# Laying the additive mask for the row maxima on ScalarE in place of TensorE, in a fused cross-attention and expert kernel

## The chip, the cores and the metric

The kernel runs on one core of a Trainium2 chip. The metric is the device time of one execution in microseconds, the median of several runs. The engines are TensorE (PE; its weight loads are the rows PEld), VectorE (DVE), ScalarE (ACT), GpSimd (POOL) and SyncE (SP); PSUM is the memory that TensorE writes, in eight banks of 128 partitions by 512 float32 columns here.

## What is computed

Two residual blocks over 64 sequences of 128 tokens with 128 features. The first is a gated cross-attention of 16 heads of 8 features onto 77 context rows, with a mask over the context; the second a layer norm and a mixture of experts (one shared, eight routed, one chosen for each token). Cut to what matters here:

```python
product = jnp.einsum('bqhd,bkhd->bhqk', q, k)
product = jnp.where(mask == 0, jnp.float32(-1e+20), product)
product = product / jnp.float32(sqrt(hd))
score = jax.nn.softmax(product, axis=-1)
out = jnp.einsum('bhqv,bvhd->bqhd', score, v).reshape(b, q_len, d)
x = x + jnp.tanh(g_xattn[0]) * (out @ Wo.T + bo)
x = x + jnp.tanh(g_ffn[0]) * ffn(layernorm(x))
```

## The kernel before, in words

Each engine's program is written out by hand, in order, and waits for the others by semaphores; an engine's instructions run in the order in which they are written. After a short start (constants, first transposes) comes the **attention loop** of 64 steps (`t`), one sequence each, software-pipelined over three steps; then the **expert stage**, which works on pairs of token tiles sorted by expert.

In step `t` TensorE computes the scores of sequence `t` twice. Once with the queries on the partitions, for the row maxima only: banks 0 and 1, in two halves of eight heads (`scores(t, 0)`, `scores(t, 1)`, line 1202). Once with (head, key) pairs on the partitions, for the exponentials: banks 2 to 5 (`scores_of_pairs`, line 1219), one step later. The maxima must see the mask, so ahead of each `scores` half a product of the identity with `maskneg` (`put_mask`, line 1189, 128 x 308 columns, twice) opens the accumulation in banks 0 and 1, and the scores are added to it. VectorE reduces the two banks to eight negated maxima (`take_max`, line 640). Only then may the next half be written, into the same two banks.

GpSimd splits the maxima into three bfloat16 parts (`split_max`, lines 470 to 476), TensorE transposes them into bank 2 (`transpose_max`, line 1210), ScalarE copies them to `moving` (`copy_max`, line 1018), and TensorE adds them to the pair scores (`shift`, line 1232). ScalarE takes the exponentials (`exps`, line 1023, 104 x 768), TensorE weighs the values (`weigh`, line 1251), VectorE normalises (line 648), TensorE projects (`project`, line 1278).

Beside that each step has one piece of preparation for a later quad of four sequences, `misc(t)`, that goes by `t % 4`: 0, the keys (`project_keys`, line 1183); 1, the transposes of x (`transpose_x`, line 1172); 2, those of the context (`transpose_ctx`, line 1178); 3, those of the normalised result (`transpose_h`, line 1289). All write bank 6, and ScalarE copies it out in the same step: `copy_kp` (line 1012), `copy_xT` (1003), `copy_ctxT` (1007), `copy_h` (993).

The order on TensorE within step `t` is: mask and scores of half 0, pair scores of step `t - 1`, the transpose of its maxima, the projection of step `t - 3`, `misc(t)`, the mask of half 1, the shift of step `t - 1`, scores of half 1, pair scores, `weigh(t - 2)`, the other shift of `t - 1`. In nine late steps TensorE also transposes expert weights: in five of them between that first shift and the scores of half 1, in four within `misc`. On ScalarE it is:

```python
exps(t - 2, 0)
copy_max(t - 1)
copy_kp(q + 1)      # or copy_xT, copy_ctxT, copy_h, by t % 4
exps(t - 1, 1)
make_xn(q + 1, 1)   # or make_h, by t % 4
```

After that stand, in some steps, an exponential of the router's logits, the scaling of one expert's `w2n` and the copy of transposed weights.

Of the kernel before, what the change touches and what calls it, by code (L numbers as in the profile page):

```python
# [13 lines left out]
P = 128  # L14
B, SQ, D = 64, 128, 128
SK = 77
# [4 lines left out]
GR = P // G  # L21
GK = GH * SK
# [44 lines left out]
def ge(eng, sem, value):  # L67

    if not isinstance(value, int) or value > 0:
        eng.wait_ge(sem, value)  # L70


def build(nc, A):
    ctx = ExitStack()
    with ctx:
        def sb(name, shape, dt=FP32):
            return ctx.enter_context(nc.sbuf_tensor(name, shape, dt))

        def sem(name):
            return ctx.enter_context(nc.semaphore(name))  # L80

        PS = ctx.enter_context(nc.psum_tensor("PS", [P, 8, BANK], FP32))
# [12 lines left out]
        maskneg = sb("maskneg", [P, GH, SK], BF16)  # L95
# [46 lines left out]
        kbd = sb("kbd", [P, 2, QB, GH, SP])  # L142
# [89 lines left out]
        kp_psum, kp_copied, kbd_ready = sem("kp_psum"), sem("kp_copied"), sem("kbd_ready")  # L232
        maskpad_ready = sem("maskpad_ready")
        maskT_psum, maskT_copied = sem("maskT_psum"), sem("maskT_copied")
        scores_ready, max_ready = sem("scores_ready"), sem("max_ready")
        split_step, nm_split = sem("split_step"), sem("nm_split")
        nmT_psum, moving_ready = sem("nmT_psum"), sem("moving_ready")
        shifted, exp_done = sem("shifted"), sem("exp_done")
# [716 lines left out]
        def _(act):  # L955
# [14 lines left out]
            def make_xn(q, pair):  # L970

                if q in STATS_FOR and pair == 0:
                    act.wait_ge(stats_ready, STATS_FOR[q])
                if pair == 0:
                    ge(act, xT_psum, q)
                normalised(xn, QB * q + 2 * pair)
                ins = normalised(xn, QB * q + 2 * pair + 1)
                if pair == 1:
                    ins.then_inc(xn_ready, 1)

            def make_h(q, pair):

                if pair == 0:
                    act.wait_ge(root_step, 10 * q + 10)
                    ge(act, hT_psum, q)
                for b in (QB * q + 2 * pair, QB * q + 2 * pair + 1):
                    ins = nc.scalar.activation(hx[:, b % QB, :], X[:, b, 0:D], ACT.Identity, bias=X[:, b, D + 1:D + 2], scale=X[:, b, D:D + 1])
                if pair == 1:
                    ins.then_inc(h_ready, 1)

            def copy_h(q, bank=6):
                act.wait_ge(hT_psum, q + 1)
                nc.scalar.activation(hq[:], PS[:, bank, :], ACT.Identity,
                                     bias=beta[:], scale=gamma[:]).then_inc(hT_copied, 1)

            def copy_lgT(q):
                act.wait_ge(lgT_psum, q + 1)
                nc.scalar.copy(lgT[:], PS[:, 6, 0:P]).then_inc(lgT_copied, 1)

            def copy_xT(q):  # L1000
                act.wait_ge(xT_psum, q + 1)
                ge(act, shifted, 2 * QB * (q - 1))
                nc.scalar.copy(xT[:, q % 2], PS[:, 6, :]).then_inc(xT_copied, 1)

            def copy_ctxT(q):
                act.wait_ge(ctxT_psum, q + 1)
                nc.scalar.copy(ctxT[:], PS[:, 6, 0:QB * SK]).then_inc(ctxT_copied, 1)

            def copy_kp(q):
                act.wait_ge(kp_psum, q + 1)  # L1010
                ge(act, kbd_ready, QB * q)
                nc.scalar.copy(kp[:].rearrange("p j k -> p (j k)"), PS[:, 6, 0:QB * SK]).then_inc(kp_copied, 1)  # L1012

            def copy_max(b):

                act.wait_ge(nmT_psum, b + 1)
                ge(act, shifted, 2 * b)
                nc.scalar.copy(moving[0:PARTS * H, :], PS[0:PARTS * H, 2, 0:P]).then_inc(moving_ready, 1)

            def exps(b, u):  # L1020
                act.wait_ge(shifted, 2 * b + 2 - u)
                ge(act, pv_done, b - 1)
                nc.scalar.activation(PT[:, b % 2, 2 * u:2 * u + 2, :], PS[0:CR, 2 + 2 * u:4 + 2 * u, 0:CH * P], ACT.Exp,  # L1023
                                     scale=float(1.0 / np.sqrt(HD))).then_inc(exp_done, 1)
# [17 lines left out]
            def copy_wT(e):  # L1042

                act.wait_ge(wT_psum, e + 1)
                nc.scalar.copy(W1T[:, e], PS[:, 6, 0:F])
                nc.scalar.copy(W2T[:, e], PS[:, 6, F:2 * F]).then_inc(wT_copied, 1)
# [11 lines left out]
            for t in range(B + 1):  # L1058
                q, j = t // QB, t % QB
                if j == 0 and q >= 3:  # L1060
                    copy_lgT(q - 3)
                if t >= 2:
                    exps(t - 2, 0)
                if 1 <= t < B + 1:
                    copy_max(t - 1)
                if j == 0 and q + 1 < NQ:
                    copy_kp(q + 1)
                if j == 1 and q + 1 < NQ:
                    copy_xT(q + 1)
                if j == 2 and q + 2 < NQ:  # L1070
                    copy_ctxT(q + 2)
                if j == 3 and 2 <= q < NQ:
                    copy_h(q - 2)
                if t in WT_EARLY:
                    copy_wT(WT_EARLY[t])
                if 1 <= t < B + 1:
                    exps(t - 1, 1)
                if t == 4:
                    make_xn(2, 0)
                if j == 0 and q + 1 < NQ:  # L1080
                    make_xn(q + 1, 1)
                if t > 3 and j == 3 and q + 2 < NQ:
                    make_xn(q + 2, 0)
                if j in (1, 2) and q >= 2:
                    make_h(q - 2, j - 1)
                if j == 1 and q >= 3:
                    exp_logits(q - 3)
                if t - 1 in TERNARY_2_AT:
                    scale_w2(TERNARY_2_AT[t - 1])
                if t in WT_LATE:  # L1090
                    copy_wT(WT_LATE[t])
# [33 lines left out]

            first_experts = load_experts(0)
            exps(B - 1, 0)
            exp_logits(NQ - 3)
            make_h(NQ - 2, 0)
# [26 lines left out]
        def _(pe):  # L1156
# [28 lines left out]
            def put_mask(b, u):  # L1185

                ge(pe, max_ready, 2 * b + u)
                for v in range(2):
                    nc.tensor.matmul(PS[:, v, 0:GK], identb[:], maskneg[:].rearrange("p i k -> p (i k)"),  # L1189
                                     start=True, stop=False)  # L1190

            def scores(b, u):

                q, j = b // QB, b % QB
                if u == 0:
                    if j == 0:
                        pe.wait_ge(xT_copied, q + 1)
                    pe.wait_ge(kbd_ready, b + 1)
                for v in range(2):
                    g = 2 * u + v  # L1200
                    r = slice(g * GR, (g + 1) * GR)
                    ins = nc.tensor.matmul(PS[:, v, 0:GK].rearrange("p (i k) -> p i k", k=SK), xT[r, q % 2, j * P:(j + 1) * P],  # L1202
                                           kbd[r, q % 2, j, :, 0:SK], start=False, stop=True, tile_position=(g * GR, 0))
                ins.then_inc(scores_ready, 1)

            def transpose_max(b):
# [172 lines left out]
                                 start=True, stop=True).then_inc(wvo_psum, 1)  # L1379

            for t in range(B + 1):
                if t < B:
                    put_mask(t, 0)
                    scores(t, 0)
                if 1 <= t < B + 1:
                    scores_of_pairs(t - 1, 1)
                    transpose_max(t - 1)
                if t >= 3:
                    q, j = t // QB - 3, t % QB
                    project(t - 3, q if q >= 0 and j == 0 else None, q if q >= 0 and j == 2 else None)  # L1390
                misc(t)
                if t < B:
                    put_mask(t, 1)
                if 1 <= t < B + 1:
                    shift(t - 1, 1)
                if t in WT_LATE:
                    misc_free(t)
                    transpose_weights(WT_LATE[t])
                if t < B:
                    scores(t, 1)  # L1400
                if 1 <= t < B + 1:
                    scores_of_pairs(t - 1, 0)
                if t == 1:
                    project_values()
                if t == 0:
                    transpose_constants()
                if t == B:
                    shift(t - 1, 0)
                if 2 <= t < B + 2:
                    weigh(t - 2)  # L1410
                if t < B and t % QB == 3 and t >= 2 * QB:
                    logits_by_expert(t // QB - 2)
                if 1 <= t < B:
                    shift(t - 1, 0)
# [123 lines left out]
```

## Time and profile before

| what | before |
|---|---|
| median of 3 runs | 536.08 us (535.29 to 537.5) |
| span of the profiled execution, first to last instruction | 534.6 us |
| TensorE busy | 504.9 us, 94% of the span |
| VectorE busy | 431.4 us, 81% |
| GpSimd busy | 374.7 us, 70% |
| ScalarE busy | 318.0 us, 59% |
| mean granted clock of TensorE | 0.986 of full speed |

The profile is that of one execution; for it the span is given, and its own time, with what lies around the span, is not listed apart from the three runs. Busy time is the sum of an engine's instructions; matmuls overlap one another by a little in the record, so a stretch costs what lies from the start of one to the start of the next.

### The profile page before, as it was taken

The page shows a single profiled execution, that of the slowest core. Times are in us where ns is not written, and L with a number is a line of the kernel's source. Part 1 is how long each engine was busy: PE and PEld are TensorE (multiplying, and loading weights), DVE is VectorE, ACT ScalarE, POOL GpSimd, SP SyncE. Part 2 cuts the span into 40 slices and gives each one's busy share as a digit, 9 for nine tenths or more (in the row PEclk, how much of TensorE's full clock was granted, in tenths as well). Part 3 has the DMA queues.
Part 4 walks back from the last instruction along what each step waited for, and adds up shares of the span by engine and source line. Part 5 has one row for each costly group of instructions (what it writes and reads, how often), then busy time and mean ns, then how long its engine had stood idle before and what let it go on. Part 6 is the DMA issues. An engine that isn't in the chain of part 4 may idle for free.

```text
span 534.6 us, 21344 instructions
## 1 busy us (share of the span) xinstructions
PE 504.9 (94%) x8178; PEld 424.8 (79%) x8178; DVE 431.4 (81%) x1255; ACT 318.0 (59%) x713; POOL 374.7 (70%) x828
## 2 busy tenths in 40 slices
PE   7999999999999999999999999999989899999991
PEld 2578787788788888888888888787778799999990
DVE  6788889988888888887888676788887888898971
ACT  2535465556556555566666665554588777777770
POOL 6467887777686877878778676775745777666663
PEclk8999999999999999999999999999999999999997
DMA  6835041021220202112021120200140343222110
GB/s 158 223 106 150 18 135 52 13 62 33 68 59 26 65 25 77 37 47 65 26 78 41 31 65 13 65 14 18 48 112 34 92 122 98 76 77 77 38 40 10
DMA packets 53427, 34.66 MB, mean 65 GB/s; under 512 B 6002, under 2 KB 50750, under 8 KB 53328
## 3 DMA queue, kind: packets, MB, share of 16 engines
q1 hardware_dynamic: 48432, 24.72, 17.6%
q0 software_dynamic: 4320, 8.53, 4.5%
q8 instruction: 66, 1.08, 0.9%
q14 instruction: 33, 0.27, 0.2%
q10 hardware_dynamic: 576, 0.05, 0.1%
HBM read 24.16 MB, written 9.59 MB: 63 GB/s over the span
## 4 chain that ended last, share of the span: by engine, by line
PE 75%; DVE 14%; issue 3%; POOL 3%; ACT 2%; DMA 1%; POOLq 0%; ACTq 0%; DVEq 0%
PE PS L1251 14%; PE PS L1219 9%; PE PS L1202 8%; PE PS L1232 8%; PE PS L1189 5%; PE PS L1456 5%; PE PS L1460 5%; PE PS L1278 5%; PE PS L1444 3%; PE PS L1437 3%; DVE nm L640 3%; DVE rinv L648 2%; PE PS L1210 2%; PE PS L1183 1%; PE PS L1426 1%
## 5 line engine op out<-in xcount | busy, mean ns | idle before, releaser
L1023 ACT ACTIVATE shared<-PS 104x768 f32<-104x768 f32 x128 | 103.6, 809 | 68.6 <-PE PS L1232 68.4
L640 DVE TENSOR_REDUCE nm<-PS 128x8 f32<-128x616 f32 x128 | 101.9, 796 | 29.9 <-PE PS L1202 22.2
L1219 PE MATMUL PS<-xT,kbd 32*104 32x128 f32 x1536 | 115.8, 282 | 0.0
L1202 PE MATMUL PS<-kbd,xT 32*128 32x308 f32 x512 | 100.8, 470 | 0.0
L535 POOL DMA_INDIRECT out<-res,tin x71 | 74.9, 1055 | 34.0 <-DVE res L895 19.2
L1219 PEld LDWEIGHTS PS<-xT,kbd 32*104 32x104 f32 x1536 | 89.1, 164 | 0.1
L499 POOL DMA_INDIRECT rows<-X,pos_i x64 | 66.4, 1037 | 21.5 <-issue 8.2
L648 DVE RECIPROCAL rinv<-PS 128x128 f32<-128x128 f32 x64 | 61.2, 957 | 20.0 <-PE PS L1251 19.0
L1232 PEld LDWEIGHTS PS<-moving,pairsel 128*104 128x104 bf16 x768 | 55.8, 127 | 14.9 <-issue 12.3
L1232 PE MATMUL PS<-moving,pairsel 128*104 128x128 bf16 x768 | 66.3, 222 | 0.0
L1189 PE MATMUL PS<-maskneg,identb 128*128 128x308 bf16 x256 | 54.5, 295 | 2.2 <-DVE nm L640 2.0
L1202 PEld LDWEIGHTS PS<-kbd,xT 32*128 32x128 f32 x512 | 38.3, 183 | 21.7 <-issue 17.3
L1251 PE MATMUL PS<-shared,own 104*32 104x128 f32 x1536 | 55.2, 277 | 0.0
L1251 PE MATMUL PS<-shared,vm 104*32 104x128 f32 x1536 | 53.7, 273 | 0.0
L470 POOL CAST nm<-nm 128x16 bf16<-128x16 f32 x64 | 13.5, 211 | 56.5 <-DVE nm L640 56.4
L400 POOL TENSOR_TENSOR kbd<-kp,rowsel 128x308 f32<-128x308 f32 x64 | 44.8, 701 | 2.9 <-ACT kp L1012 2.3
L1456 PE MATMUL PS<-W2T,shared 128*128 128x128 f32 x284 | 45.2, 282 | 1.0 <-ACT shared L1116 1.0
L1251 PEld LDWEIGHTS PS<-shared,own 104*32 104x32 f32 x1536 | 38.0, 109 | 8.8 <-issue 0.2
L1460 PE MATMUL PS<-W2T,shared 128*128 x284 | 43.3, 275 | 0.0
L1251 PEld LDWEIGHTS PS<-shared,vm 104*32 104x32 f32 x1536 | 43.3, 110 | 0.0
L1116 ACT ACTIVATE shared<-PS,wabs 128x128 f32<-128x128 f32 x142 | 40.5, 377 | 0.0
L456 POOL TENSOR_TENSOR vm<-ctxq,own 104x192 f32<-104x192 f32 x64 | 38.3, 599 | 1.2
(224 smaller groups left out, 1052.5 us busy)
## 6 DMA issues: line engine op xcount, KB each, us to landing
ctxq<-in_ctx SPq DMA_DIRECT2D x32, 154.0 KB
tin<-rows SPq DMA_DIRECT2D x71, 66.0 KB, 2.0
X<-in_x SPq DMA_DIRECT2D x7, 512.0 KB, 6.8
ctxp<-in_ctx SPq DMA_DIRECT2D x16, 154.0 KB
ctxq<-in_ctx SPq DMA_DIRECT2D x16, 104.0 KB
ctxq<-in_ctx SPq DMA_DIRECT2D x16, 102.0 KB
out<-res,tin POOLq DMA_INDIRECT x71, 2.4
w2n<-in_ew SPq DMA_DIRECT2D x1, 1024.0 KB, 5.6
```

What stands on the lines that cost most here:

```text
L499: nc.gpsimd.indirect_dma_start(out=A["rows"][:, :], out_offset=row_of(pos_i[:, b:b + 1]), in_=X[:, b, :], in_offset=None).then_inc((sorted ...
L535: nc.gpsimd.indirect_dma_start(out=A["out"].rearrange("b q d -> (b q) d"), out_offset=row_of(tin[:, k, a, ROW - 1:ROW]), in_=res[:, k, a, ...
L640: nc.vector.tensor_reduce(nm[:, b % 2, 2 * u * GH:2 * (u + 1) * GH].rearrange("p (g i) -> p g i", g=2), PS[:, 0:2, 0:GK].rearrange("p g (i ...
L648: nc.vector.reciprocal(rinv[:], PS[:, bank, P:2 * P]).then_inc(rinv_done, 1)
L1023: nc.scalar.activation(PT[:, b % 2, 2 * u:2 * u + 2, :], PS[0:CR, 2 + 2 * u:4 + 2 * u, 0:CH * P], ACT.Exp, scale=float(1.0 / np.sqrt(HD))) ...
L1189: nc.tensor.matmul(PS[:, v, 0:GK], identb[:], maskneg[:].rearrange("p i k -> p (i k)"), start=True, stop=False)
L1202: ins = nc.tensor.matmul(PS[:, v, 0:GK].rearrange("p (i k) -> p i k", k=SK), xT[r, q % 2, j * P:(j + 1) * P], kbd[r, q % 2, j, :, 0:SK], s ...
L1219: nc.tensor.matmul(PS[0:CR, 2 + g, c * P:(c + 1) * P], kbd[r, q % 2, j].rearrange("p i k -> p (i k)")[:, c * CR:(c + 1) * CR], xT[r, q % 2 ...
L1232: ins = nc.tensor.matmul(PS[0:CR, 2 + g, c * P:(c + 1) * P], pairsel[:, g].rearrange("p i k -> p (i k)")[:, c * CR:(c + 1) * CR], moving[: ...
L1251: ins = nc.tensor.matmul(PS[g * GR:(g + 1) * GR, bank, col:col + P], w[:, c, :] if col else w[:, c, g, :], PT[:, b % 2, g, c * P:(c + 1) * ...
L1456: nc.tensor.matmul(PS[:, 4 + s, 2 * a * P:(2 * a + 1) * P], h1s[:, s, f, a * P:(a + 1) * P], W2T[:, E, f, :], start=f == 0, stop=f == FB - 1)
L1460: ins = nc.tensor.matmul(PS[:, 4 + s, (2 * a + 1) * P:(2 * a + 2) * P], h1r[:, s, a, f], W2T[:, bass.ds(e, 1), f, :].squeeze(1), start=f = ...
```

## The change

ScalarE gets a new instruction, `lay_mask(b, u)`: it waits until VectorE has taken the maxima of the half before (`max_ready`) and copies `maskneg` (bfloat16, 308 columns, read twice) into banks 0 and 1, 616 float32 columns in one instruction. TensorE's `scores` wait for that (`mask_laid`) and add to what lies in the banks. `put_mask` is called only in the first step, for its two halves; so 126 of 128 pairs of mask products go, and 126 copies come.

```diff
+            def lay_mask(b, u):
+
+                act.wait_ge(max_ready, 2 * b + u)
+                nc.scalar.copy(PS[:, 0:2, 0:GK], maskneg[:].rearrange("p i k -> p (i k)").unsqueeze(1).broadcast_to([P, 2, GK])).then_inc(mask_laid, 1)
+
...
                 if t in WT_EARLY:
                     copy_wT(WT_EARLY[t])
+                if 1 <= t < B:
+                    lay_mask(t, 1)
                 if 1 <= t < B + 1:
                     exps(t - 1, 1)
...
+                if t + 1 < B:
+                    lay_mask(t + 1, 0)
                 if j == 1 and q >= 3:
                     exp_logits(q - 3)
...
                     pe.wait_ge(kbd_ready, b + 1)
+                ge(pe, mask_laid, 2 * b - 1 + u if b > 0 else 0)
...
             for t in range(B + 1):
+                if t == 0:
+                    put_mask(t, 0)
                 if t < B:
-                    put_mask(t, 0)
                     scores(t, 0)
...
                 misc(t)
-                if t < B:
+                if t == 0:
                     put_mask(t, 1)
                 if 1 <= t < B + 1:
                     shift(t - 1, 1)
```

The matmuls of `put_mask` and `scores` also get `skip_group_check=True`, which changes no instruction. Line numbers below 1018 stay; `exps` is line 1028 in the changed kernel, `shift` 1243, `scores` 1212, and line 1023 there is the mask copy.

On ScalarE, one step with a context copy (`t % 4` is 2), from the copy of the maxima to the next step's exponentials, before:

```order
L1018 CAST moving<-PS 48x128 [waits shifted,nmT_psum]
L1007 COPY ctxT<-PS 128x308 [waits ctxT_psum]
L1023 ACTIVATE shared<-PS 104x768 [waits pv_done,shifted]
L987 ACTIVATE hx<-X 128x128 x2
L1056 ACTIVATE w2n<-w2n,wabs 128x256 [waits quantised]
L1023 ACTIVATE shared<-PS 104x768 [waits pv_done,shifted]
```

The same step in the changed kernel:

```order
L1018 CAST moving<-PS 48x128 [waits shifted,nmT_psum]
L1007 COPY ctxT<-PS 128x308 [waits ctxT_psum]
L1023 CAST PS<-maskneg 128x2x308 [waits max_ready]
L1028 ACTIVATE shared<-PS 104x768 [waits pv_done,shifted]
L987 ACTIVATE hx<-X 128x128 x2
L1023 CAST PS<-maskneg 128x2x308 [waits max_ready]
L1061 ACTIVATE w2n<-w2n,wabs 128x256 [waits quantised]
L1028 ACTIVATE shared<-PS 104x768 [waits pv_done,shifted]
```

The first mask copy stands behind the copy of `misc` and ahead of the exponentials, the second behind the step's normalisation.

On TensorE, the middle of such a step, from `misc` (the context's transposes) to the scores of half 1, before:

```order
L1178 MATMUL PS<-ident,ctxp 128x77 [waits ctxp_in1,xT_copied]
L1178 MATMUL PS<-ident,ctxp 128x77 x3
L1189 MATMUL PS<-maskneg,identb 128x308 [waits max_ready]
L1189 MATMUL PS<-maskneg,identb 128x308
L1232 MATMUL PS<-moving,pairsel 104x128 [waits moving_ready]
L1232 MATMUL PS<-moving,pairsel 104x128 x5
L1202 MATMUL PS<-kbd,xT 128x308 x2
```

And in the changed kernel:

```order
L1187 MATMUL PS<-ident,ctxp 128x77 [waits ctxp_in0,xT_copied]
L1187 MATMUL PS<-ident,ctxp 128x77 x3
L1243 MATMUL PS<-moving,pairsel 104x128 [waits moving_ready]
L1243 MATMUL PS<-moving,pairsel 104x128 x5
L1212 MATMUL PS<-kbd,xT 128x308 [waits mask_laid]
L1212 MATMUL PS<-kbd,xT 128x308
```

The two mask products are gone, and the scores, which waited for nothing there, wait for the mask copy.

## Rows read from the trace of the kernel before

**Rows 1.** The page, part 4: the chain of waits, share of the span by engine.

```profile
PE 75%; DVE 14%; issue 3%; POOL 3%; ACT 2%; DMA 1%; POOLq 0%; ACTq 0%; DVEq 0%
```

**Rows 2.** Windows: busy us of PE, PEld, DVE, ACT, POOL; clock, DMA share, GB/s.

```profile
200.00:250.00 50.00, 50.00 (x957) 41.40 (x949) 41.62 (x107) 30.11 (x61) 39.23 (x94) 1.00 0.20 58
```

**Rows 3.** Timeline of step 41 (x transposes): start us, us, engine, line, operation.

```profile
246.88 0.54 PE L1232 MATMUL PS<-moving,pairsel 128*104 128x128 bf16 x6
247.25 0.42 PE L1189 MATMUL PS<-maskneg,identb 128*128 128x308 bf16 x2
247.45 0.81 ACT L1023 ACTIVATE shared<-PS 104x768 f32<-104x768 f32 x1 [0.79 <-PE PS L1232]
...
247.61 0.53 PE L1202 MATMUL PS<-kbd,xT 32*128 32x308 f32 x2
...
248.44 0.80 DVE L640 TENSOR_REDUCE nm<-PS 128x8 f32<-128x616 f32 x1
...
248.45 0.24 PE L1210 MATMUL PS<-identb,nm 128*48 128x128 bf16 x1
...
248.94 0.60 PE L1172 MATMUL PS<-ident,xn 128*128 128x128 f32 x4
...
249.38 0.42 PE L1189 MATMUL PS<-maskneg,identb 128*128 128x308 bf16 x2
...
249.58 0.58 ACT L1003 COPY xT<-PS 128x512 f32<-128x512 f32 x1 [0.60 <-PE PS L1172]
249.64 0.50 PE L1232 MATMUL PS<-moving,pairsel 128*104 128x128 bf16 x6
...
250.07 0.53 PE L1202 MATMUL PS<-kbd,xT 32*128 32x308 f32 x2
...
252.37 0.54 PE L1232 MATMUL PS<-moving,pairsel 128*104 128x128 bf16 x6
```

**Rows 4.** Groups by line, ScalarE: count, busy us, mean ns, idle before, releaser.

```profile
L993 ACT ACTIVATE hq<-PS,beta,gamma 128x512 f32<-128x512 f32 x16 | 12.4, 777 | 9.5 <-PE PS L1289 9.5
...
L1003 ACT COPY xT<-PS 128x512 f32<-128x512 f32 x16 | 9.4, 585 | 10.9 <-PE PS L1172 10.9
L1012 ACT COPY kp<-PS 128x308 f32<-128x308 f32 x16 | 6.6, 414 | 16.2 <-PE PS L1183 12.9 <-POOL kbd L400 3.3
```

**Rows 5.** Timeline of steps 40, 42 and 43: shift, copy of misc, second scores.

```profile
241.19 0.54 PE L1232 MATMUL PS<-moving,pairsel 128*104 128x128 bf16 x6
...
244.09 0.41 ACT L1012 COPY kp<-PS 128x308 f32<-128x308 f32 x1 [0.79 <-PE PS L1183]
...
244.58 0.53 PE L1202 MATMUL PS<-kbd,xT 32*128 32x308 f32 x2
...
255.14 0.41 ACT L1007 COPY ctxT<-PS 128x308 f32<-128x308 f32 x1 [0.67 <-PE PS L1178]
...
255.63 0.53 PE L1202 MATMUL PS<-kbd,xT 32*128 32x308 f32 x2
...
257.93 0.54 PE L1232 MATMUL PS<-moving,pairsel 128*104 128x128 bf16 x6
...
260.64 0.78 ACT L993 ACTIVATE hq<-PS,beta,gamma 128x512 f32<-128x512 f32 x1 [0.60 <-PE PS L1289]
...
261.13 0.53 PE L1202 MATMUL PS<-kbd,xT 32*128 32x308 f32 x2
...
261.31 0.80 ACT L1023 ACTIVATE shared<-PS 104x768 f32<-104x768 f32 x1
...
263.64 0.54 PE L1232 MATMUL PS<-moving,pairsel 128*104 128x128 bf16 x6
```

**Rows 6.** Timeline of step 49: a weight load that waits for a ScalarE copy.

```profile
294.49 0.58 ACT L1003 COPY xT<-PS 128x512 f32<-128x512 f32 x1 [0.60 <-PE PS L1172]
...
295.12 0.20 PEld L1316 LDWEIGHTS PS<-ident,w1n 128*128 128x128 f32 x2 [0.22 <-ACT xT L1003]
...
295.71 0.53 PE L1202 MATMUL PS<-kbd,xT 32*128 32x308 f32 x2
```

More of the change, by code:

```diff
@@ L234, in build @@
         maskT_psum, maskT_copied = sem("maskT_psum"), sem("maskT_copied")
-        scores_ready, max_ready = sem("scores_ready"), sem("max_ready")
+        scores_ready, max_ready, mask_laid = sem("scores_ready"), sem("max_ready"), sem("mask_laid")
         split_step, nm_split = sem("split_step"), sem("nm_split")
@@ L1189, in put_mask @@
                     nc.tensor.matmul(PS[:, v, 0:GK], identb[:], maskneg[:].rearrange("p i k -> p (i k)"),
-                                     start=True, stop=False)
+                                     start=True, stop=False, skip_group_check=True)
             def scores(b, u):
@@ L1202, in scores @@
                     ins = nc.tensor.matmul(PS[:, v, 0:GK].rearrange("p (i k) -> p i k", k=SK), xT[r, q % 2, j * P:(j + 1) * P],
-                                           kbd[r, q % 2, j, :, 0:SK], start=False, stop=True, tile_position=(g * GR, 0))
+                                           kbd[r, q % 2, j, :, 0:SK], start=False, stop=True, tile_position=(g * GR, 0),
+                                           skip_group_check=True)
                 ins.then_inc(scores_ready, 1)
```

## Prediction

> **What bounds the kernel now.** I read the chain of waits first: 75% of the span lies on TensorE, 14% on VectorE, 2% on ScalarE [rows 1]. The windows say where: between 200 and 250 us, inside the attention loop, TensorE is busy all 50 us at full granted clock (the 2.4 GHz level) and ScalarE 30 [rows 2]. So the loop of 64 steps runs at TensorE's pace, in a cycle of four steps that differ only in the small piece of work `misc` and in the copy by which ScalarE takes it out of PSUM.
>
> Then I laid out one step from the timeline [rows 3]. I count from S, the start of the shift (L1232) that ends a step, 246.88. The mask products (L1189) follow at S+0.37, the first scores (L1202) at S+0.73. ScalarE's exponentials start at S+0.57, when that shift is done, and end at S+1.38. The transpose of the maxima (L1210) runs at S+1.57, `misc` (here L1172) at S+2.06, the second mask products at S+2.50, the second shift at S+2.76, the second scores at S+3.19, and the next S 2.30 later (2.51 in the one kind of step that has the logits there). Beside it ScalarE copies `misc` out, L1003, from S+2.70 to S+3.28: **that copy ends after the second scores have begun**, and costs nothing now.
>
> **What goes.** Two products per half step, 126 of the 128 half steps. A record of one (0.42 us for the pair) overlaps its neighbours, so I take start to start. In the second half, 249.38 to 249.64: 0.26 us. In the first, the scores follow the shift by 0.73 us with the mask between them and by 0.43 us without (249.64 to 250.07), so 0.30 [rows 3]. Together 0.56 us per step.
>
> **Of the first 0.30 only 0.14 reaches the end.** L1210 writes the bank that the exponentials read, and waits for them: S+1.38, plus 0.05 from the end of a ScalarE copy to the TensorE load that waited for it (294.49 + 0.58, then 295.12) [rows 6], is S+1.43 in place of S+1.57. What follows up to `misc` moves by 0.14.
>
> **What comes.** 126 copies on ScalarE, of 616 columns, from SBUF into PSUM. No ScalarE row of before writes PSUM, so the price is bounded by its copies out of PSUM. The nearest rows are 512 columns at 0.585 us and the exponential's 768 at 0.81; from 308 (0.414) to 512 columns each costs 0.84 ns, so 616 cost 0.67 us [rows 3, 4]. I take that, as 616 lies between the two. The far ends I keep are 0.41, should a write into PSUM be so much quicker that 616 columns cost what 308 do now, and 0.81. The Trainium skill says that ScalarE's cost of access is about 93 ns on SBUF and 51 ns on PSUM (Perfetto Trace Analysis, Optimizing Scalar/DVE Operations). By that each copy would be an estimated 0.04 us cheaper and the sum some 2.4 us lower; no run here shows it yet.
>
> **The wait that is added, and who stands in the queue.** ScalarE works in program order. The second half's mask copy stands behind the copy of `misc`, and the second scores now wait for it. The maxima it waits for itself are ready early (L640 starts 0.83 after the first scores and takes 0.80: S + 0.43 + 0.83 + 0.80 = S+2.06), but `misc` reaches ScalarE only at S+2.70−0.14. So the chain becomes: `misc`, its copy, mask copy, scores. ScalarE begins a next instruction 0.10 us before the last one's end when nothing else holds it (L993 ends at 261.42, the next starts at 261.31) [rows 5]. So the scores start at the copy's end now, −0.14 −0.10 +0.67 +0.05 = **0.48 us behind where the copy of `misc` ends today**. For the four kinds of step [rows 3, 4, 5], counted from S:
> - L1012 (keys): copy ends at 3.31, scores 3.39 → 3.79, +0.40
> - L1003 (x): 3.28, scores 3.19 → 3.76, +0.57
> - L1007 (context): 3.18, scores 3.26 → 3.66, +0.40
> - L993 (h, 0.777 us): 3.49, scores 3.20 → 3.97, +0.77
>
> The sum is 2.14 us per four steps, 0.535 per step. TensorE, which without the mask products could start these scores 0.14 + 0.26 = 0.40 before today's times, stands idle for the rest, 0.8 to 1.2 us a step.
>
> **The other half.** The next step's first mask copy needs the second maxima: 0.83 + 0.80 + 0.04 + 0.67 + 0.05 = 2.39 us after the second scores (0.04 as from the end of L1172 to L1003 [rows 3]). TensorE asks for it at 2.30 + 0.43 = 2.73. It fits with 0.34 us to spare, hidden by the weighing products (L1251); if the copy is over 1.0 us, that cover is gone. Behind it on ScalarE wait, in some steps, the logits' exponential, the scaling of w2 or a weight copy, and the next step's exponentials, which are due at 2.30 + 0.57 = 2.87; 0.5 us fits between, and only five weight copies are longer. GpSimd, VectorE and DMAs get no new work. Steps 1 to 16, where VectorE and the key expansion are late at times, I count at the mean: the early key copies waited 3.3 us in all for GpSimd [rows 4], a wait that TensorE can now inherit, which I leave to the range.
>
> **Sum.** Five late steps transpose weights on TensorE after the copy of `misc`; there the scores come at 295.71 while a mask copy would be ready at 294.49 + 0.58 − 0.10 + 0.67 + 0.05 = 295.69 [rows 6], so they only gain 0.14: −0.7 us. The other 58 steps: 58 × 0.535 = +31.0. Together +30.3 us. The expert stage behind the loop only starts later. The profiled execution has a span of 534.6 us, 1.5 below the median of the three timed runs, 536.1; I take 1.5 as what lies around the span: 534.6 + 30.3 + 1.5 = **566.4 us**, 5.7% slower.
>
> **Rivals.**
> - *The mask copy is cheap*, 0.41 us. Then each of the 58 steps loses 0.26 less: −15 us, 551. For it: nothing in a row. Against: every ScalarE row grows with its columns.
> - *It is dear, or the late key copies surface too.* At 0.81 us: +8, 574.5; the GpSimd wait of 3.3 us on top, 578.
> - *Faster: TensorE's occupancy decides.* Were the mask in place whenever TensorE comes for it, each step would gain 0.14 + 0.26 = 0.40, times 63 = 25 us: 511. It decides from the point where the second mask copy starts by S+2.08, so that it ends 0.05 before the scores could start (S+3.19 − 0.40). The maxima come at S+2.06, so the data would just allow it, but the copy of `misc` stands ahead in ScalarE's queue until S+3.04. For it speaks the Trainium skill: find the engine with the highest occupancy and optimize it first (Perfetto Trace Analysis, Identifying the Most-Contended Engine). By that rule this change helps; the ScalarE copy rows, of which every kind waits for TensorE's `misc`, speak against.
> - *Nothing changes*: the idle time is taken out of slack that I don't see. At 536. TensorE is busy 50 of 50 us in the loop [rows 2], so I see none on its path.
>
> **How the numbers follow.** Forecast 0.74, cheap copy 0.10, dear 0.09, faster 0.05, nothing 0.02. A measurement of this kernel can tell about 0.5% from no change. Faster 0.05, same 0.02, slower 0.93. The range holds the forecast, the cheap and the dear end: 549 to 578.
>
> **What would show it.** Right: line L1189 down to 4 calls; 126 new ScalarE copies of 0.6 to 0.7 us each, starting at the end of the copy of `misc`; TensorE idle before the second scores on ScalarE, about 0.8 us or more in nearly every step; almost none before the first scores; L1210 waiting on the exponentials; a cycle of four steps of 24.6 us in place of 22.45 (L1232 from 241.19 to 263.64) [rows 5]. Wrong: a mask copy that starts before `misc` is copied, one far under 0.6 us, waits of the first scores on the mask, or granted clock below full in the loop.

## The result, and the profile after

The changed kernel takes **579.63 us** (median; 579.17 to 582.38), the kernel before 535.46 in runs beside it (535.29 to 537.5): the ratio is 1.0808, with an interval of 1.0780 to 1.0836. It is slower, as forecast, but 13 us slower than the 566.4 that were forecast, and just outside the range of 549 to 578. The profiled execution was the slowest of the five, 582.38 us with a span of 580.6 against 534.6 before, so its trace loses 46.0 us where the medians lose 44.2.

The chain of waits by engine, part 4 of the page of the kernel after; it answers to [rows 1]:

```profile
PE 58%; ACT 16%; DVE 11%; issue 9%; DMA 2%; POOL 2%; SPq 0%; POOLq 0%; ACTq 0%; DVEq 0%
```

ScalarE held 2% of the path and now holds 16%. The same window as in [rows 2], of the kernel after (busy us of PE, PEld, DVE, ACT, POOL; clock, DMA share, GB/s):

```profile
200.00:250.00 50.00, 41.77 (x822) 34.76 (x822) 37.71 (x100) 35.76 (x69) 34.25 (x85) 1.00 0.16 45
```

TensorE, which had no idle time here, is now idle 8 of 50 us, with fewer products done. ScalarE, which took the work over, is not full either (35.76 of 50), so what costs the time is a wait and not an engine's load. Which wait, the list of TensorE's waits says (line, what it waited for, us in total, times, longest):

```profile
PE PS L1212 <- ACT PS L1023: 54.2, 61, 1.6
PE PS L1289 <- DVE oT L651: 2.9, 5, 1.8
```

L1212 are the scores, L1023 the mask copy. 61 waits for 126 copies: it is one of the two halves that waits. By the timeline it is the second: its scores start 0.05 or 0.06 us behind the end of their mask copy in all 63 steps, the first ones within 0.15 us of theirs in five early steps alone (1, 2, 4, 5 and 8). And the ScalarE groups by line (count, busy us, mean ns, idle before, releaser), which answer to [rows 4]:

```profile
L1023 ACT CAST PS<-maskneg 128x616 f32<-128x616 bf16 x126 | 85.5, 679 | 27.0 <-DVE nm L640 26.8
...
L1003 ACT COPY xT<-PS 128x512 f32<-128x512 f32 x16 | 9.4, 585 | 9.4 <-PE PS L1181 9.4
```

The mask copy takes 0.679 us; 0.67 was forecast from the slope between the copies of 308 and 512 columns. The Trainium skill's lower cost of access to PSUM (Perfetto Trace Analysis, Optimizing Scalar/DVE Operations), by which it was an estimated 0.63, does not show here: the measurement decides.

The step itself, two steps of the kernel after from its timeline (start us, us, engine, line, operation; in brackets the idle time before and its releaser), with a context copy and then with the copy of h; they answer to [rows 5]. S is 258.80 and 264.85:

```profile
258.80 0.54 PE L1243 MATMUL PS<-moving,pairsel 128*104 128x128 bf16 x6
...
259.38 0.81 ACT L1028 ACTIVATE shared<-PS 104x768 f32<-104x768 f32 x1 [0.31 <-PE PS L1243]
...
260.30 0.10 PEld L1221 LDWEIGHTS PS<-identb,nm 128*48 128x48 bf16 x1 [0.32 <-issue]
260.33 0.22 PE L1221 MATMUL PS<-identb,nm 128*48 128x128 bf16 x1
...
261.51 0.41 ACT L1007 COPY ctxT<-PS 128x308 f32<-128x308 f32 x1 [0.67 <-PE PS L1187]
...
261.82 0.68 ACT L1023 CAST PS<-maskneg 128x616 f32<-128x616 bf16 x1
...
262.56 0.53 PE L1212 MATMUL PS<-kbd,xT 32*128 32x308 f32 x2 [0.75 <-ACT PS L1023]
...
264.85 0.54 PE L1243 MATMUL PS<-moving,pairsel 128*104 128x128 bf16 x6
...
267.50 0.78 ACT L993 ACTIVATE hq<-PS,beta,gamma 128x512 f32<-128x512 f32 x1 [0.60 <-PE PS L1300]
268.17 0.68 ACT L1023 CAST PS<-maskneg 128x616 f32<-128x616 bf16 x1
...
268.90 0.53 PE L1212 MATMUL PS<-kbd,xT 32*128 32x308 f32 x2 [1.11 <-ACT PS L1023]
```

Read the second half of the first step downwards: `misc` is copied out at 261.51, the mask copy follows 0.10 us before that copy's end, and the scores stand until it is done: S+3.76, in place of S+3.26. With the copy of h they stand until S+4.05. The chain that the prediction drew (`misc`, its copy, mask copy, scores) is there link by link. One link is longer than it was drawn: the transpose of the maxima (L1221) starts at S+1.53, not at S+1.43. The exponentials end at 260.19, its weight load begins at 260.30 and the product at 260.33: 0.14 us where 0.05 was taken.

In a late step with expert weights, the counterpart of step 49 in [rows 6], S is 327.47 (timeline of the kernel after):

```profile
330.11 0.58 ACT L1003 COPY xT<-PS 128x512 f32<-128x512 f32 x1 [0.60 <-PE PS L1181]
330.59 0.68 ACT L1023 CAST PS<-maskneg 128x616 f32<-128x616 bf16 x1
330.75 0.20 PEld L1327 LDWEIGHTS PS<-ident,w1n 128*128 128x128 f32 x2 [0.48 <-ACT xT L1003]
...
331.34 0.53 PE L1212 MATMUL PS<-kbd,xT 32*128 32x308 f32 x2
```

The transposes of the weights fill the wait, as foreseen, and the scores start as the mask copy ends: at S+3.87, where 295.71 [rows 6] was S+3.93. 0.06 us are won in such a step, 0.14 were forecast.

Last, the windows of the start of the loop, before and after (the figure behind the five engines is the granted clock, as a share of full). Kernel before:

```profile
10.00:20.00 10.00, 9.61 (x38) 4.28 (x36) 7.86 (x33) 6.31 (x17) 2.69 (x4) 0.76 0.74 182
20.00:30.00 10.00, 9.28 (x151) 7.13 (x151) 7.03 (x26) 4.28 (x8) 7.00 (x20) 1.00 1.00 259
30.00:40.00 10.00, 9.46 (x156) 7.35 (x152) 9.18 (x34) 3.58 (x7) 6.59 (x16) 1.00 0.19 46
```

Kernel after:

```profile
10.00:20.00 10.00, 7.22 (x34) 3.01 (x31) 7.99 (x32) 6.79 (x17) 2.68 (x4) 0.88 0.78 193
20.00:30.00 10.00, 8.18 (x69) 6.97 (x68) 4.67 (x16) 4.32 (x7) 4.62 (x14) 0.50 1.02 258
30.00:40.00 10.00, 9.29 (x112) 7.24 (x108) 5.37 (x16) 4.33 (x8) 5.57 (x13) 0.60 0.11 32
```

From 20 to 30 us TensorE is granted half its clock, 1.2 GHz, where it had 2.4 before, and runs 69 products in place of 151. In the 10 us ahead of that it was busy 7.22 us, against 9.61, of which before ran a part at half clock (0.76 in the mean). The half clock lasts from 17.6 to 38.1 us and comes back in step 15, from 116.6 to 120.0; before had it from 8.1 to 14.9, ahead of the loop, and not in it. This is outside anything that the forecast counted, and it was named there as a sign against it.

**Where the time went by step.** I took the start of the first maxima (L640) of each step in both traces; the difference, after less before, grows over a stretch by so much:

| steps | forecast | after | its repeat | with fill at the start | with fill at the start and in step 61 |
|---|---|---|---|---|---|
| 0 to 16 | 8.6 | 14.9 | 14.0 | 8.7 | 8.8 |
| 16 to 48 | 17.1 | 20.5 | 20.5 | 20.3 | 20.2 |
| 48 to 58 | 2.0 | 3.0 | 3.0 | 3.0 | 3.0 |
| 58 to 63 | 2.7 | 7.1 | 7.0 | 6.8 | 4.5 |

The last three columns are experiments below. The forecast is 0.535 a step, with the five weight-transposing steps of 48 to 58 at −0.14. The first maxima of step 0 stand 0.5 us earlier in the trace after, and 1.0 us more is lost behind step 63, so the column of the kernel after leads to 46.0 us of span where 30.3 were forecast.

### The profile page after: what moved, and what is told of

Same layout as the page of the kernel before. It is cut to its first block, busy times and chain, and to the rows that moved or that the text cites. A ratio compares the mean times of both kernels' runs of the same rounds, so it can differ in the third digit from the quotient of the medians.

```text
span 580.6 us, 21014 instructions
## 1 busy us (share of the span) xinstructions
PE 488.1 (84%) x7926; PEld 415.6 (72%) x7926; DVE 429.4 (74%) x1255; ACT 394.7 (68%) x839; POOL 375.4 (65%) x828
## 4 chain that ended last, share of the span: by engine, by line
PE 58%; ACT 16%; DVE 11%; issue 9%; DMA 2%; POOL 2%; SPq 0%; POOLq 0%; ACTq 0%; DVEq 0%
PE PS L1262 13%; ACT shared L1028 7%; ACT PS L1023 7%; PE PS L1212 6%; PE PS L1230 5%; PE PS L1468 5%; PE PS L1472 5%; PE PS L1289 4%; PE PS L1243 4%; PE PS L1456 4%; PE PS L1449 3%; DVE nm L640 2%; PE PS L1221 2%; PE PS L1181 1%; PE PS L1438 1%
## 5 line engine op out<-in xcount | busy, mean ns | idle before, releaser
L640 DVE TENSOR_REDUCE nm<-PS 128x8 f32<-128x616 f32 x128 | 101.8, 795 | 67.5 <-PE PS L1212 50.4
L1212 PE MATMUL PS<-kbd,xT 32*128 32x308 f32 x512 | 105.0, 487 | 54.4 <-ACT PS L1023 54.2
L1230 PE MATMUL PS<-xT,kbd 32*104 32x128 f32 x1536 | 120.0, 289 | 0.0
L1023 ACT CAST PS<-maskneg 128x616 f32<-128x616 bf16 x126 | 85.5, 679 | 27.0 <-DVE nm L640 26.8
L1230 PEld LDWEIGHTS PS<-xT,kbd 32*104 32x104 f32 x1536 | 92.6, 170 | 0.1
L1212 PEld LDWEIGHTS PS<-kbd,xT 32*128 32x128 f32 x512 | 39.9, 189 | 69.6 <-ACT PS L1023 60.1
L1243 PE MATMUL PS<-moving,pairsel 128*104 128x128 bf16 x768 | 68.1, 226 | 0.0
L1262 PE MATMUL PS<-shared,own 104*32 104x128 f32 x1536 | 57.1, 283 | 0.0
L1262 PE MATMUL PS<-shared,vm 104*32 104x128 f32 x1536 | 55.4, 279 | 0.0
L1262 PEld LDWEIGHTS PS<-shared,vm 104*32 104x32 f32 x1536 | 44.8, 113 | 0.3
L1122 ACT ACTIVATE shared<-PS,wabs 128x256 f32<-128x256 f32 (+1 forms) x72 | 33.2, 474 | 9.7 <-PE PS L1456 5.3
```

Source lines behind the costliest of these rows:

```text
L640: nc.vector.tensor_reduce(nm[:, b % 2, 2 * u * GH:2 * (u + 1) * GH].rearrange("p (g i) -> p g i", g=2), PS[:, 0:2, 0:GK].rearrange("p g (i ...
L1023: nc.scalar.copy(PS[:, 0:2, 0:GK], maskneg[:].rearrange("p i k -> p (i k)").unsqueeze(1).broadcast_to([P, 2, GK])).then_inc(mask_laid, 1)
L1230: nc.tensor.matmul(PS[0:CR, 2 + g, c * P:(c + 1) * P], kbd[r, q % 2, j].rearrange("p i k -> p (i k)")[:, c * CR:(c + 1) * CR], xT[r, q % 2 ...
L1243: ins = nc.tensor.matmul(PS[0:CR, 2 + g, c * P:(c + 1) * P], pairsel[:, g].rearrange("p i k -> p (i k)")[:, c * CR:(c + 1) * CR], moving[: ...
L1262: ins = nc.tensor.matmul(PS[g * GR:(g + 1) * GR, bank, col:col + P], w[:, c, :] if col else w[:, c, g, :], PT[:, b % 2, g, c * P:(c + 1) * ...
```

## The experiments

Theories: **A**, the loss in the steady loop is ScalarE's order, the mask copy of half 1 behind the copy of `misc`; its rival is that a mask copy on ScalarE costs by itself, wherever it stands. **C**, the rest of the loss is TensorE's clock, which falls where the new waits leave it idle; its rival is that the early and late steps wait for something else. (Other letters in the expectations are explained there.) A cycle is the four steps 40 to 43, from S to S; 22.45 us before and 24.94 in the change. Diffs are against the changed kernel; line numbers in some kernels differ by one or two.

### The change again

> The changed kernel as it is, a second time. Two theories on the 20 us at half clock at the start of the loop (15.5 to 36 us in the first profile, 6.0 to 12.8 before): if the waits for the mask copies hold the clock down there, the stretch stands again, at about the same place, and steps 0 to 3 take some 8 us more than before; if it was an accident of that execution, the stretch is gone or short and the span is 4 to 6 us less, about 575 us. Time 579 to 582 us either way for the median.

No edit. Measured: 579.81 us (576.47 to 580.93), ratio 1.0777 [1.0718, 1.0836]. The bounds in the expectation are 2.1 us too early against the windows above: the stretches are those named there, 17.6 to 38.1 us and 8.1 to 14.9. The half clock at the loop's start is there again, from 19.2 to 36.3 us, and in step 15; steps 0 to 4 lose 7.0, steps 0 to 16 14.0.

```profile
20.00:30.00 10.00, 9.28 (x78) 7.85 (x78) 4.56 (x17) 4.23 (x9) 5.59 (x14) 0.50 1.04 268
```

So that stretch belongs to the kernel and is no accident of one execution. Here the clock falls in a wait of 1.29 us for the first mask copy; in the first trace it fell in one of 1.26 us for VectorE's maxima in step 0, ahead of every mask copy, so there the new waits did not begin the stretch.

### The second mask copy ahead of the copy of misc

```diff
                     copy_max(t - 1)
+                if 1 <= t < B:
+                    lay_mask(t, 1)
                 if j == 0 and q + 1 < NQ:
                     copy_kp(q + 1)
...
-                if 1 <= t < B:
-                    lay_mask(t, 1)
                 if 1 <= t < B + 1:
                     exps(t - 1, 1)
```

> The second half's mask copy moved ahead of the copy of misc in ScalarE's program, nothing else changed. Theory Q (the loss is the place in ScalarE's queue): the second scores start 2.89 us after the shift (3.19 to 3.39 before), 0.30 less per step, 63 x 0.30 = 19 us faster than before: 515 to 530 us. Rival E (ScalarE's load or the copies as such cost the time): above 565 us, since the same 126 copies are there.

Measured: **529.85 us** (527.34 to 532.41), ratio 0.9881 [0.9831, 0.9931]: faster than the kernel before, with the same copies and the same products. The wait of the scores for the mask falls from 54.2 us (61 times) to 10.1 (24), and the cycle of four steps from 24.94 to 21.66. The order was the loss. It lies at the upper edge of what was expected: 0.20 us a step are won over the kernel before, where 0.30 were hoped for. A step with the copy of h shows why, timeline of this kernel:

```profile
228.44 0.54 PE L1243 MATMUL PS<-moving,pairsel 128*104 128x128 bf16 x6
...
228.91 0.53 PE L1212 MATMUL PS<-kbd,xT 32*128 32x308 f32 x2
...
230.05 0.79 DVE L640 TENSOR_REDUCE nm<-PS 128x8 f32<-128x616 f32 x1
...
230.87 0.68 ACT L1023 CAST PS<-maskneg 128x616 f32<-128x616 bf16 x1 [0.38 <-DVE nm L640]
...
231.48 0.77 ACT L993 ACTIVATE hq<-PS,beta,gamma 128x512 f32<-128x512 f32 x1
231.60 0.19 PEld L1212 LDWEIGHTS PS<-kbd,xT 32*128 32x128 f32 x2 [0.30 <-ACT PS L1023]
231.60 0.53 PE L1212 MATMUL PS<-kbd,xT 32*128 32x308 f32 x2 [0.15 <-ACT PS L1023]
```

The mask copy now waits for the maxima alone, but VectorE takes those 1.14 us after the first scores began, where [rows 3] have 0.83. The copy starts at S+2.43 and the scores at S+3.16.

### Only one half on ScalarE

First half alone (second edit: `put_mask(t, 1)` for `t < B`):

```diff
-                if 1 <= t < B:
-                    lay_mask(t, 1)
...
-                ge(pe, mask_laid, 2 * b - 1 + u if b > 0 else 0)
+                if u == 0:
+                    ge(pe, mask_laid, b)
```

> ScalarE lays the mask only for the first half of each step; TensorE keeps its mask products for the second half. Theory Q: the copy is hidden behind the weighing products and the transpose of the maxima moves by 0.04 us only, as it waits for the exponentials: 530 to 537 us, within 1% of before. Rival E: half of the copies, half of the loss: about 557 us.

Measured: 534.95 us (533.2 to 538.79), ratio 0.9962 [0.9937, 0.9987]. The cycle is 22.18, against 22.45 before.

Second half alone, behind the copy of `misc` (`put_mask(t, 0)` for `t < B`):

```diff
-                if t + 1 < B:
-                    lay_mask(t + 1, 0)
...
-                ge(pe, mask_laid, 2 * b - 1 + u if b > 0 else 0)
+                if u == 1:
+                    ge(pe, mask_laid, b)
```

> ScalarE lays the mask only for the second half of each step (behind the copy of misc); TensorE keeps its products for the first half. Theory Q: the whole loss is here, about 0.62 to 0.68 us per step: 573 to 582 us. Rival E: half of the copies, half of the loss: about 557 us.

Measured: 578.67 us (576.35 to 579.92), ratio 1.0782 [1.0732, 1.0832]. Its row of waits:

```profile
PE PS L1211 <- ACT PS L1023: 52.5, 58, 2.0
```

The whole loss is in this half; the first costs nothing and wins a little. 63 mask copies on ScalarE are harmless or cost over 40 us, by where they stand. One thing does not fit a simple sum: by the medians this kernel loses nearly what the change loses, though it has no half clock from 20 to 40 us and loses only 7.2 us in steps 0 to 16. Its cycle is longer instead, 25.21: with TensorE's mask ahead of the first scores the second ones start 0.06 or 0.07 us later than in the change (S+3.82 against 3.76 with a context copy). That makes up a part; in the traces the two are 6 us apart (40.0 and 46.0 us of span).

### Second half alone, ahead of the copy of misc

The two edits together: `lay_mask(t, 1)` behind `copy_max`, no `lay_mask(t + 1, 0)`, TensorE masks half 0.

```diff
                     copy_max(t - 1)
+                if 1 <= t < B:
+                    lay_mask(t, 1)
...
-                if t + 1 < B:
-                    lay_mask(t + 1, 0)
```

> ScalarE lays the mask for the second half only, ahead of the copy of misc; TensorE keeps its products for the first half. Theory Q (place in the queue): the second scores start 0.26 us earlier than before in each step and the transpose of the maxima keeps its place, 63 x 0.26 = 16 us: 518 to 524 us, better than with both halves moved, whose exponentials are pushed by ScalarE's load. Rival: the gain of the kernel with both halves came from both alike: half of it, 531 us or more.

Measured: 531.74 us (530.71 to 534.0), ratio 0.9900 [0.9868, 0.9932]. Faster than before, but a miss by 8 us: the number was the rival's. Timeline of this kernel, a step with the copy of h:

```profile
232.63 0.54 PE L1242 MATMUL PS<-moving,pairsel 128*104 128x128 bf16 x6
...
233.37 0.53 PE L1211 MATMUL PS<-kbd,xT 32*128 32x308 f32 x2
...
234.20 0.80 DVE L640 TENSOR_REDUCE nm<-PS 128x8 f32<-128x616 f32 x1
...
235.04 0.68 ACT L1023 CAST PS<-maskneg 128x616 f32<-128x616 bf16 x1 [0.29 <-DVE nm L640]
...
235.77 0.53 PE L1211 MATMUL PS<-kbd,xT 32*128 32x308 f32 x2
```

With TensorE's mask between the shift and the first scores these come at S+0.74, and from there the chain is rigid: 0.83 to the maxima, 0.84 to the copy, 0.73 to the scores, together S+3.14. In steps 40 to 43 it is S+3.13. Before, the scores came at S+3.20 (3.20, 3.27 and 3.39 in the other kinds): 0.07, 0.07, 0.14 and 0.26 are won, 0.54 in a cycle; measured are 22.45 − 21.92 = 0.53. My expectation had left out that the first half's mask delays the maxima.

### The spare time of the first half

Half 0 alone, with its copy written twice, the second behind the first:

```diff
                 act.wait_ge(max_ready, 2 * b + u)
+                nc.scalar.copy(PS[:, 0:2, 0:GK], ...).then_inc(mask_once, 1)
+                act.wait_ge(mask_once, b)
                 nc.scalar.copy(PS[:, 0:2, 0:GK], ...).then_inc(mask_laid, 1)
```

> ScalarE lays the mask for the first half only, but writes it twice, the second write waiting for the first (some 0.75 us more); TensorE keeps its products for the second half. If the copy for the first half has the 0.34 us to spare that was forecast, 0.4 us a step come onto the chain: 63 x 0.4 = 25 us, 557 to 562 us. If it has none, 47 us: 582. If the cover is far longer than thought: about 535.

Measured: 559.14 us (557.49 to 560.8), ratio 1.0407 [1.0372, 1.0442], 24.2 us more than with one copy, 0.38 a copy in the mean. The groups of ScalarE in this kernel, and one step of its timeline:

```profile
L1024 ACT CAST PS<-maskneg 128x616 f32<-128x616 bf16 x63 | 42.6, 677 | 16.7 <-DVE nm L641 16.0
L1026 ACT CAST PS<-maskneg 128x616 f32<-128x616 bf16 x63 | 42.6, 676 | 2.0
```

```profile
244.79 0.68 ACT L1024 CAST PS<-maskneg 128x616 f32<-128x616 bf16 x1
...
245.50 0.68 ACT L1026 CAST PS<-maskneg 128x616 f32<-128x616 bf16 x1
...
246.29 0.22 PEld L1214 LDWEIGHTS PS<-kbd,xT 32*128 32x128 f32 x2 [0.54 <-issue]
246.32 0.53 PE L1214 MATMUL PS<-kbd,xT 32*128 32x308 f32 x2 [0.42 <-ACT PS L1026]
```

The second copy starts 0.71 us after the first (245.50 and 244.79) and costs 0.38, which would leave 0.33 spare, where the prediction had 0.34. That the mean comes out so is luck. Of the 26.1 us that this trace is longer than the one with a single copy, 12.5 fall into steps 0 to 16, where TensorE stands at half clock in four stretches between 18.9 and 73.5 us, 17 us in all (there it is one, of 3.4, after 18 us). Later a second copy costs 0.22 us a step in steps 28 to 35 and 0.47 in steps 40 to 43; no run says why it changes. The spare time is better read in the change itself: there the first scores of steps 40 to 43 start 0.58, 0.42, 0.36 and 0.36 us after the end of their mask copy, and where they wait for it, as in all 63 steps here, 0.14 (246.18 to 246.32). So 0.22 to 0.44 are spare, 0.29 in the mean.

### The start of the loop

TensorE masks the first four steps (`put_mask` for `t < 4`, `lay_mask` from step 4 on):

```diff
-                if 1 <= t < B:
+                if 4 <= t < B:
                     lay_mask(t, 1)
...
-                if t + 1 < B:
+                if 4 <= t + 1 < B:
                     lay_mask(t + 1, 0)
...
-                if t == 0:
+                if t < 4:
                     put_mask(t, 0)
...
```

> The changed kernel, but TensorE lays the masks in steps 0 to 3 as before; ScalarE from step 4 on. Theory C (the waits for mask copies hold TensorE at half clock in the first steps): the half-clock stretch of 17 to 20 us at the start of the loop is gone, the loss up to step 4 is under 2 us instead of 7, time 572 to 575 us. Rival: those steps lose their time to the chain of copies itself, or the stretch comes whatever masks them: two steps' worth at most, 577 to 580 us.

Measured: 575.73 us (573.98 to 576.03), ratio 1.0718 [1.0681, 1.0754]. 0.7 us above the range of theory C. Steps 0 to 4 lose 1.6 us in place of 7.9, and steps 0 to 16 8.7. The half clock is not gone: it comes for two short stretches, 19.5 to 23.0 and 67.3 to 70.7 us, in place of 17.6 to 38.1 and 116.6 to 120.0.

The change whole, and TensorE given products to do in steps 0 and 1 that nothing uses: 17 of 128x512 on a tile of ones, added work that leaves the computation as it is.

```diff
                 if t == 0:
+                    keep_busy(5)
                     put_mask(t, 1)
                 if 1 <= t < B + 1:
                     shift(t - 1, 1)
+                if t == 1:
+                    keep_busy(4)
...
                     transpose_constants()
+                    keep_busy(8)
```

> The changed kernel with 17 added products of ones (128 x 512) on TensorE in steps 0 and 1, where it waits; they compute nothing that is used, and no wait is removed. Theory C: the clock stays at the upper level from the start of the loop, 573 to 577 us in spite of the added work. Rival (the chain of copies costs the time and the low clock only goes with it): 580 to 584 us.

Measured: 576.03 us (575.48 to 577.16), ratio 1.0738 [1.0703, 1.0772], 3.6 us under the change with more work in it. Its windows:

```profile
10.00:20.00 10.00, 9.91 (x42) 4.34 (x41) 7.37 (x32) 6.64 (x17) 2.69 (x4) 0.79 0.72 183
20.00:30.00 10.00, 8.51 (x95) 5.74 (x95) 6.30 (x23) 5.58 (x11) 5.96 (x16) 1.00 1.01 262
30.00:40.00 10.00, 8.35 (x181) 6.92 (x181) 7.83 (x28) 5.24 (x8) 5.46 (x17) 1.00 0.15 39
```

The clock is full from 20 to 40 us, and steps 0 to 16 lose 8.7 us. That is close to the forecast of 8.6, but only as a sum: the single steps lose between −0.1 and 1.6 us. One reserve: this execution ran at half clock from 7.5 to 14.3 us, ahead of the first filler (17.59), as the kernel before did (8.1 to 14.9); the change did not, and its repeat only from 9.0 to 12.4. The kernel of the next section, with the same fillers in steps 0 and 1, speaks against the reserve: it ran at half clock from 8.3 to 11.7, like the repeat, and then at full clock up to 39.1 us, where the repeat's clock fell at 19.2. Its window, to be held against the repeat's:

```profile
20.00:30.00 10.00, 8.51 (x128) 6.33 (x130) 5.85 (x22) 5.56 (x10) 5.94 (x15) 1.00 1.02 258
```

The times alone would not decide it: the interval of the ratio lies below that of the change (1.0780 to 1.0836), but overlaps that of its repeat. And 1.3 of the 6.2 us between 14.9 and 8.7 are the half clock in step 15, which is gone too, though no filler stands near it; why is open.

### Step 61

The same, and eight more fillers ahead of the projection in step 61. There the change's TensorE waited 1.79 us for VectorE's `oT`, up to 406.72, and worked at half clock from 406.7 to 413.5.

```diff
+                if t == B - 3:
+                    pe.wait_ge(wT_copied, WT_EARLY[B - 4] + 1)
+                    keep_busy(8, 6)
```

> As the kernel with 17 filler products in steps 0 and 1, and 8 more of them in step 61, ahead of its projection, where TensorE waits 1.8 us for VectorE and the profile shows 7 us at half clock. Theory C (the clock falls with TensorE's waits and costs more than they do): no half-clock stretch in steps 60 and 61, steps 58 to 63 lose 4 to 5 us against before in place of 7, time 1.5 to 3 us under the kernel with the first fillers alone: 573 to 575 us. Rival: the late loss is the waits for VectorE and the longer copies of weights: steps 58 to 63 lose 7 us again.

Measured: 573.46 us (572.36 to 575.19), ratio 1.0696 [1.0659, 1.0732]. Timeline of this kernel in step 61:

```profile
397.51 0.22 PE L1221 MATMUL PS<-identb,nm 128*48 128x128 bf16 x1
397.66 1.90 PE L1170 MATMUL PS<-onesb 128*128 128x512 bf16 x8
399.52 0.49 PE L1289 MATMUL PS<-WVO,oT 128*128 128x128 f32 x2
```

The eight fillers lie where the wait was, the half clock is gone from these steps, and steps 58 to 63 lose 4.5 us in place of 6.8. So 2.4 us of the late loss are the clock. The other 1.8 above the forecast have no experiment, but the rows say where they lie. In steps 58, 60, 61 and 62 ScalarE's two copies of transposed weights stand between `misc` and the mask copy. In step 60 of this kernel they end at S+3.40 and the scores start at S+4.03, where before they started at S+3.44; steps 58 to 62 take 0.86, 0.78, 1.31, 0.75 and 0.76 us more than before, and the forecast had counted each at 0.535.

### Further along the best order

Against the kernel with the second mask copy ahead, the copies `copy_lgT` and `scale_w2` go behind `exps(t - 2, 0)`, so that the exponentials, for which the transpose of the maxima waited, come sooner:

```diff
-                if j == 0 and q >= 3:
-                    copy_lgT(q - 3)
                 if t >= 2:
                     exps(t - 2, 0)
+                if j == 0 and q >= 3:
+                    copy_lgT(q - 3)
+                if t - 2 in TERNARY_2_AT:
+                    scale_w2(TERNARY_2_AT[t - 2])
...
-                if t - 1 in TERNARY_2_AT:
-                    scale_w2(TERNARY_2_AT[t - 1])
```

> As the kernel with the second half's mask copy ahead of the copy of misc, and two more pieces of ScalarE's step (the scaling of w2n and the copy of the router's logits) moved from ahead of the next exponentials to behind them. Theory Q in full (what ScalarE does ahead of what TensorE waits for is the price): four steps take 21.25 us in place of 21.63, 0.1 us less a step, 522 to 526 us. Rival (VectorE and ScalarE are by now full and set the pace): no change, 527 to 531 us.

Measured: 529.21 us (527.18 to 530.79), ratio 0.9862 [0.9835, 0.9890]; cycle 21.54, against 21.66. A miss: that wait was halved (0.8 us from 1.8), but a cycle won 0.12 us where 0.38 were expected, over steps 16 to 48 the two traces differ by 0.2 us, and the times by 0.6, inside the noise. What bounds this version stays open. TensorE's weight load for that transpose waits 5.9 us in all for GpSimd's split of the maxima (L476) now, and 6.1 in the version above, where before it was 0.7, so the maxima's way over VectorE and GpSimd is the suspect; no run separates it.

## Why the prediction missed

- **The mechanism held.** ScalarE's queue decides, and the copy of `misc` ahead of the mask copy is the wait: shown by putting the copy ahead (579.8 to 529.9 us) and by doing one half at a time (535.0 and 578.7).
- **The price of the copy held**: 0.679 us for 0.67. The dear and the cheap copy are out. The wait of the early key copies for GpSimd, which was left to the range, is there in steps 4 and 8 (0.9 and 1.5 us of ScalarE's time), and some of it surfaces: step 8 takes 1.2 us more than before, a later step with the keys 0.6. Other early steps lose less than the mean, so it does not show in their sum.
- **The other half held**: 0.34 us to spare were forecast, 0.29 in the mean are there in the settled loop, and TensorE waits there in five early steps alone. The 0.05 us in that sum was too small as well (0.14 where TensorE waits).
- **The term of the transpose was too small.** "S+1.38, plus 0.05 from the end of a ScalarE copy to the TensorE load" became 0.14: the load that waited began 0.11 after the exponentials, and its product 0.03 later. Per step S to S the loss in steps 40 to 43 is 0.49 (keys), 0.66 (x), 0.49 (context), 0.85 (h), each 0.08 or 0.09 above the forecast. That makes 2.49 in the cycle in place of 2.14, 24.94 us in place of 24.6, and, eight cycles long, 2.8 of the 3.4 us that steps 16 to 48 lost beyond the forecast. This is read from the rows; no run took it alone.
- **"Steps 1 to 16 counted at the mean" failed**, and with it the unspoken step that the clock stays as it was. The new waits fall on steps in which TensorE had idle time already: at the loop's start 14.9 us were lost for 8.6, with TensorE at half clock from 17.6 to 38.1 us and in step 15. Masking four steps on TensorE, or filling its idle time, brings that to 8.7 in the traces; the median falls by 3.9 and 3.6 us. In step 61 the same costs 2.4 us. And the four late steps whose weight copies stand ahead of the mask copy were counted at the mean too, without a reason.
- **The rest**: of the 15.7 us between 30.3 and the trace's 46.0 (by the medians the miss is 13.2), the start makes 6.3, steps 16 to 48 3.4, steps 48 to 58 1.0, steps 58 to 63 4.4 (2.4 of it clock), behind the loop 1.0, and −0.5 comes from step 0's own start. Of the 1.0 in steps 48 to 58 0.4 are the five weight steps, which won 0.3 us in all where 0.7 were forecast. The 2 us left of steps 58 to 63 (1.8 in the trace with all fillers) and the 1.0 behind the loop have no experiment.
- **The rival of the other side** was put rightly, with "the copy of misc stands ahead in ScalarE's queue" as its condition: with that removed the kernel is faster, though by 1.2% [0.7%, 1.7%] and not by the 25 us that the rival promised; in the step shown the mask copy then waits for the maxima. The Trainium skill's rule to optimize the most-contended engine first (Perfetto Trace Analysis, Identifying the Most-Contended Engine) judges TensorE not by the busy share of its products but by its matmul work against the peak and the busy share of its weight loads. The latter is 79% in the kernel before, beside VectorE's 81%, so the rule is less clear than it looked from the 94%. In the order of the change TensorE was relieved of 126 pairs of products and the time rose by 8%.

## What to carry to other kernels

The work moved to an engine with idle time was paid here by its place in that engine's queue and not by the engine's share. Before such a move, find what stands ahead of it, when that one's own operand comes, and put the new instruction where its operands are ready first. Moving one instruction here turned 8% slower into 1% faster. And the new waits were dearer here where the matmul engine already stood still for a while, at the start and the end of the loop: look there for the granted clock before counting such steps at the mean.

## What the runs showed of the hardware that was not expected

Products that nothing uses shortened the kernel: 17 of them at the loop's start took the change from 579.6 to 576.0 us, eight more in step 61 to 573.5. And what passes from the end of a ScalarE instruction to the product that waits for it was not one number: 0.14 us from the exponentials to the transposing product, 0.06 from the mask copy to the second scores (262.50 to 262.56), but 0.14 from the mask copy to the first scores (246.18 to 246.32, where the first scores wait), which are the same kind of product. So the transposing product is not special. In the program the two slow ones stand behind waits for two semaphores or more and the quick one behind one; no run tested whether that is the reason.
